# Causal masks on VectorE, first data in four transfers, norm epsilon in the aggregate, rows in two halves

### What does this kernel compute?

```python
def attn0(x, Wq, Wk, Wv, Wo):            # 16 heads of 16
    q, k, v = proj(Wq), proj(Wk), proj(Wv)
    scores = einsum('bhqd,bhkd->bhqk', q, k) * scale
    w = where(tril(ones((T, T))), relu(scores + 0.1), 0.0)
    w = w / (sum(w, -1, keepdims=True) + 1e-6)
    return merge(einsum('bhqk,bhkd->bhqd', w, v)) @ Wo.T

def ffn0(x):                             # 256 -> 1024 -> 256
    h = fwht(x * SU_ug) / 64
    h = silu(h @ W_gate.T * s_gate) * (h @ W_up.T * s_up)
    return (fwht(h * SU_dp) / 64) @ W_down.T * s_down

# attn1: 32 query and 8 key heads of 64, rms norm of q and k, rope,
#        softmax over the last 64 keys; ffn1: plain silu gate
x = layernorm(x + attn0(x)); x = layernorm(x + ffn0(x))
x = layernorm(x + attn1(x)); x = layernorm(x + ffn1(x))

def layernorm(x):                        # eps 1e-5
    return (x - mean(x)) / sqrt(var(x) + eps)
```

### What was edited?

The first data (keys' weights, input, queries' weights) come in four transfers, two for each half of the contraction: what the queries need (224 KB), then the rest (288 KB). The bf16 matmuls of the mask are gone; both masks are products with 0 and 1 on VectorE. The aggregate of a norm's statistics takes in a constant record that carries epsilon, so that the separate addition goes. The normed own rows of layers 0 to 2 (but not of layer 1, which is only centred) are written in two halves, and the first transpose waits for the first half alone. All eight lists of steps and the banks are new; 8 matmuls of zeros stand at the start in place of 12.

```diff
-WARM = (12, 5)
+WARM = (8, 5)
...
             for kb in range(KB):
-                load(first[:, kb], f"first_{kb}", dram["first"][:, kb])
+                load(first[:, kb, early_at:], f"first_q{kb}", dram["first"][:, kb, early_at:])
+                load(first[:, kb, 0:early_at], f"first_k{kb}", dram["first"][:, kb, 0:early_at])
...
-                if kb == TT - 1:
-                    pe.wait_ge(mask0_set, 2)
-                    for o, _ in banks:
-                        nc.tensor.matmul(o[:, 0:2 * n], eye[:],
-                                         later_keys[:].rearrange("p (a q) -> p a q", a=1).to_broadcast([P, 2, P]),
-                                         start=True, stop=False, skip_group_check=True)
...
                 if kb == TT - 2:
                     pe.wait_ge(masked, m + 1)
+                if kb == TT - 1:
+                    pe.wait_ge(own_masked, m + 1)
...
             def xt_first(w, kb):
 
-                emptied(pe, ("y", 0, w))
+                if w and kb == 0:
+                    pe.wait_ge(rows_half, 1)
+                else:
+                    emptied(pe, ("y", 0, w))
...
-                nc.vector.tensor_copy(eye[:], ident).then_inc(mask0_set, 1)
-                nc.vector.tensor_scalar(later_keys[:], tri, -1.0, MASKED, ALU.add, ALU.mult).then_inc(mask0_set, 1)
...
+            def mask_own(m):
+
+                emptied(dve, *[("scores0", m, TT - 1, g) for g in range(4)])
+                w = wt[:, m, TT - 1, :, :, HALO:NA].rearrange("p g a q -> p (g a) q")
+                nc.vector.tensor_tensor(w, w, tri.rearrange("p (a q) -> p a q", a=1).to_broadcast([P, 8, OWN]),
+                                        ALU.mult).then_inc(own_masked, 1)
+
+            def mask_halo(m):
+
+                load_wait(dve, "early")
+                emptied(dve, *[("scores0", m, TT - 2, g) for g in range(4)])
+                w = wt[:, m, TT - 2, :, :, 0:HALO].rearrange("p g a q -> p (g a) q")
+                nc.vector.tensor_tensor(w, w, tri_halo.rearrange("p (a q) -> p a q", a=1).to_broadcast([P, 8, HALO]),
+                                        ALU.mult).then_inc(masked, 1)
...
-                    link(nc.vector.bn_stats(stats[:], ps[:, 7, 0:C]))
-                    link(nc.vector.bn_aggr(mv[:, 1, :], stats[:]))
+                    link(nc.vector.bn_stats(stats[:, 0, :], ps[:, 7, 0:C]))
+                    nc.vector.bn_aggr(mv[:, 1, :], stats[:].rearrange("p h s -> p (h s)")).then_inc(ln_var, 1)
...
-                nc.vector.tensor_scalar(var_eps[:, w:w + 1], mv[:, w, 1:2], LN_EPS, None, ALU.add).then_inc(ln_var, 1)
...
                 o, done = take(dve, ("y", layer, w))
-                nc.vector.tensor_scalar(rows[w], o[:, 0:C if w else P], mv[:, w, 0:1], rstd[:, w:w + 1],
+                cut = P if w and layer < 3 else 0
+                if cut:
+                    nc.vector.tensor_scalar(rows[w][:, 0:cut], o[:, 0:cut], mv[:, w, 0:1], rstd[:, w:w + 1],
+                                            ALU.subtract, ALU.mult).then_inc(rows_half, 1)
+                nc.vector.tensor_scalar(rows[w][:, cut:], o[:, cut:C if w else P], mv[:, w, 0:1], rstd[:, w:w + 1],
                                         ALU.subtract, ALU.mult).then_inc(done, 1)
...
+            for tile, at in ((stats, 1), (stats_halo, 2)):
+                nc.gpsimd.memset(tile[:, at, 2:3], LN_EPS * C).then_inc(eps_set, 1)
```

Of TensorE's list in the front, the beginning and the end (the projections, and what stands around the Hadamard products):

```diff
-    ("k0", 0, 0), ("q0", 0, 0), ("k0", 1, 0), ("q0", 0, 1), ("k0", 0, 1), ("q0", 1, 0), ("q0", 1, 1), ("k0", 1, 1),
+    ("q0", 1, 0), ("q0", 0, 0), ("k0", 0, 0), ("q0", 0, 1), ("k0", 1, 0), ("k0", 0, 1), ("q0", 1, 1), ("k0", 1, 1),
...
-    ("prep_down", 0), ("at0", 0), ("at0", 1), ("wo0", 0, 0), ("wo0", 1, 0), ("wo0", 0, 1), ("wo0", 1, 1),
-    ("prep_down", 1), ("prep_down", 2), ("prep_down", 3), ("xt_first", 0, 0), ("xt_first", 1, 1), ("xt_first", 1, 0),
-    ("hada", 1), ("hada", 0),)
...
+    ("at0", 0), ("at0", 1), ("wo0", 0, 0), ("wo0", 1, 0), ("wo0", 0, 1), ("wo0", 1, 1), ("prep_down", 0),
+    ("prep_down", 1), ("xt_first", 0, 0), ("xt_first", 1, 0), ("xt_first", 1, 1), ("prep_down", 2), ("hada", 1),
+    ("hada", 0), ("prep_down", 3),)
```

More of the change, by code:

```diff
@@ L58 @@
 FRONT_BANKS = {
[L59 to L62, removed]
+    "q0": (4, 5),
+    "k0": (3, 2),
+    "v0": (5, 2),
+    "scores0": (((1, 0, 3, 4), (1, 3, 0, 4), (3, 0, 4, 5), (2, 1, 0, 3)), ((4, 5, 2, 1), (0, 4, 5, 2), (5, 2, 1, 3), (1, 3, 0, 4))),
     "turn0": (5, 4),
     "at0": (5, 4),
-    "xt_first": ((5,), (4, 2)),
+    "xt_first": ((3,), (5, 2)),
@@ L66 @@
     "hada": (4, 5),
-    "prep_down": (3, 5, 4, 3),
+    "prep_down": (5, 4, 1, 3),
 }
-RING = (0, 1, 2, 3, 5, 4)
+RING = (0, 2, 1, 5, 4, 3)
 PV_ORDER = (0, 1, 2, 3)
 FRONT_TENSOR = (
[5 rows of a table removed]
-    ("prep_down", 1), ("prep_down", 2), ("prep_down", 3), ("xt_first", 0, 0), ("xt_first", 1, 1), ("xt_first", 1, 0),
-    ("hada", 1), ("hada", 0),)
-FRONT_SCALAR = (
[L83 to L87, removed]
@@ L89 @@
-FRONT_VECTOR = (
[L90 to L94, removed]
[5 rows of a table added]
@@ new lines @@
+    ("prep_down", 1), ("xt_first", 0, 0), ("xt_first", 1, 0), ("xt_first", 1, 1), ("prep_down", 2), ("hada", 1),
+    ("hada", 0), ("prep_down", 3),)
+FRONT_SCALAR = (
+    ("k0", 0), ("q0", 1), ("relu", 0, 0, 0), ("relu", 0, 0, 2), ("v0", 0), ("relu", 0, 3, 0), ("relu", 0, 3, 2),
+    ("relu", 1, 0, 0), ("relu", 1, 0, 2), ("relu", 0, 2, 0), ("relu", 0, 2, 2), ("relu", 0, 1, 0), ("relu", 0, 1, 2),
+    ("relu", 1, 2, 0), ("relu", 1, 2, 2), ("relu", 1, 1, 0), ("relu", 1, 1, 2), ("relu", 1, 3, 0), ("relu", 1, 3, 2),
+    ("out_sums", 0), ("seed_first", 0), ("out_sums", 1), ("seed_first", 1), ("preload", "silu"), ("at0", 0),
+    ("at0", 1), ("sign_down", 0), ("sign_down", 1), ("xt_first", 1), ("sign_down", 2), ("hada", 0), ("sign_down", 3),)
@@ new lines @@
+FRONT_VECTOR = (
+    ("constants",), ("q0", 0), ("k0", 1), ("relu", 0, 0, 1), ("relu", 0, 0, 3), ("relu", 0, 3, 1), ("relu", 0, 3, 3),
+    ("relu", 1, 0, 1), ("relu", 1, 0, 3), ("mask_own", 0), ("relu", 0, 2, 1), ("relu", 0, 2, 3), ("mask_halo", 0),
+    ("v0", 1), ("relu", 0, 1, 1), ("relu", 0, 1, 3), ("relu", 1, 2, 1), ("relu", 1, 2, 3), ("mask_halo", 1),
+    ("relu", 1, 1, 1), ("relu", 1, 1, 3), ("relu", 1, 3, 1), ("relu", 1, 3, 3), ("mask_own", 1), ("turn0", 0),
+    ("turn0", 1), ("ln_stats", 0, 0), ("ln_stats", 0, 1), ("ln_rows", 0, 0), ("ln_rows", 0, 1), ("xt_first", 0),
+    ("xt_first", 1), ("hada", 1),)
@@ L96 @@
 FRONT_GPSIMD = (
[L97 to L100, removed]
+    ("tree_piece", 0, 3), ("tree_piece", 0, 1), ("tree_piece", 0, 0), ("tree_piece", 0, 2), ("tree_piece", 1, 2),
@@ L102 @@
+    ("tree_piece", 1, 1), ("tree_piece", 1, 0), ("tree_piece", 1, 3), ("tree_piece", 2, 1), ("tree_piece", 2, 0),
+    ("tree_piece", 2, 2), ("tree_piece", 2, 3), ("ln_stats", 0, 0), ("ln_stats", 0, 1), ("scale_down", 0),
+    ("scale_down", 1), ("scale_down", 2), ("scale_down", 3),)
 PV_GROUPS = [(0, 1), (2, 3), (4, 5), (6,), (7,)]
 BANKS = {
-    "xt": (4, 5),
-    "k1": (4, 5),
+    "xt": (6, 5),
+    "k1": (6, 5),
     "v1": (6, 7),
-    "turn_k": (2, 5),
-    "q1": (6, 3, 6, 4, 6, 5, 5, 4),
@@ L109 @@
-    "sums_q": (2, 5, 5, 4, 6, 5, 6, 6),
-    "turn_p": (4, 6, 5, 5, 6, 5, 6, 4),
-    "pv1": (6, 5, 5, 6, 6),
+    "turn_k": (1, 2),
+    "q1": (4, 3, 4, 5, 6, 5, 5, 5),
+    "sums_q": (5, 6, 4, 4, 6, 4, 6, 4),
+    "turn_p": (4, 6, 6, 6, 6, 5, 6, 4),
+    "pv1": (4, 6, 5, 6, 6),
 }
@@ L116 @@
     ("halo_down", 0), ("halo_down", 1), ("halo_down", 2), ("halo_down", 3), ("halo_down", 4), ("halo_down", 5),
[4 rows of a table removed]
-    ("turn_p", 2), ("scores1", 5), ("sums_q", 6), ("turn_p", 3), ("out1", 0), ("scores1", 6), ("sums_q", 7),
-    ("pv1", 1), ("out1", 1), ("scores1", 7), ("turn_p", 4), ("turn_p", 5), ("out1", 2), ("out1", 3), ("turn_p", 6),
-    ("pv1", 2), ("pv1", 3), ("turn_p", 7), ("out1", 4), ("out1", 5), ("pv1", 4), ("out1", 6), ("out1", 7),)
[3 rows of a table added]
+    ("turn_p", 0), ("sums_q", 4), ("scores1", 3), ("sums_q", 5), ("turn_p", 1), ("q1", 7), ("sums_q", 6),
[4 rows of a table added]
 SCALAR_ORDER = (
[L126 to L129, removed]
+    ("xt", 1), ("squares_k", 1), ("xt", 0), ("squares_q", 0), ("squares_q", 1), ("squares_k", 0), ("squares_q", 2),
+    ("turn_k", 1), ("turn_k", 0), ("squares_q", 3), ("v1", 1), ("squares_q", 4), ("exps", 0), ("squares_q", 5),
+    ("exps", 1), ("v1", 0), ("squares_q", 6), ("turn_p", 0), ("exps", 2), ("turn_p", 1), ("seed", 1),
+    ("squares_q", 7), ("exps", 3), ("pv1", 0), ("turn_p", 2), ("exps", 4), ("turn_p", 3), ("exps", 5), ("pv1", 1),
     ("exps", 6), ("turn_p", 4), ("turn_p", 5), ("exps", 7), ("turn_p", 6), ("pv1", 2), ("pv1", 3), ("turn_p", 7),
@@ L133 @@
 VECTOR_ORDER = (
[L134 to L138, removed]
@@ L139 @@
-    ("eps_q", 6), ("rope_q", 7), ("probs", 4), ("bounds", 6), ("eps_q", 7), ("probs", 5), ("bounds", 7),
```

(98 more changed lines are left out.)

### What does the profiler show before the change?

One profiled execution on the slowest core, in us unless ns is written; L12 is line 12 of the kernel. 1 busy time (PEld: TensorE's weight loads), 2 busy tenths in 40 slices (PEclk: granted clock), 3 DMA queues, 4 the chain that ended last, 5 costly groups with the idle time before them and its releaser, 6 DMA issues.

```text
span 117.2 us, 2692 instructions; the slowest of 8 cores (114.2 to 117.2 us)
## 1 busy us (share of the span) xinstructions
PE 103.8 (89%) x999; PEld 74.5 (64%) x999; DVE 57.0 (49%) x194; ACT 54.9 (47%) x159; POOL 46.3 (40%) x55
## 2 busy tenths in 40 slices
PE   6879999938999779999999997999999999499950
PEld 2235664414645369999658576787877887299920
DVE  5003536433254612243356999999897502322131
ACT  4004354533673652212615173999999846121100
POOL 1000069999920980000014989985663000100010
PEclk9999999999999999999999999999999999999999
DMA  1899899999999998200000000000000000000001
GB/s 21 196 282 316 268 358 316 318 342 333 338 324 350 305 364 322 87 0 0 0 0 0 6 0 0 0 6 3 6 3 6 3 0 0 0 6 0 0 0 45
DMA packets 2461, 14.41 MB, mean 123 GB/s; under 512 B 272, under 2 KB 656, under 8 KB 1296
## 3 DMA queue, kind: packets, MB, share of 16 engines
q1 hardware_dynamic: 2448, 14.24, 38.0%
HBM read 14.11 MB, written 0.13 MB: 122 GB/s over the span
## 4 chain that ended last, share of the span: by engine, by line
PE 53%; issue 15%; DMA 11%; POOL 8%; DVE 6%; ACT 2%; SPq 2%; POOLq 1%; DVEq 0%; ACTq 0%
DMA down_tree<-in_down 11%; PE psum L533 9%; POOL down_tree L1106 7%; PE psum L663 6%; PE psum L567 4%; PE psum L648 4%; PE psum L625 3%; PE psum L519 3%; DVE scores_bounded L1061 3%; PE psum L634 3%; PE psum L436 3%; PE psum L544 2%; PE psum L553 2%; SPq L692 2%; PE psum L578 2%
## 5 line engine op out<-in xcount | busy, mean ns | idle before, releaser
L1119 POOL TENSOR_TENSOR ln_rstd<-ln_var_eps,minus_half 128x1 f32<-128x1 f32 x6 | 3.3, 550 | 46.7 <-DVE ln_var_eps L949 46.7
L1106 POOL TENSOR_TENSOR down_tree<-down_tree 128x512 f32<-128x512 f32 x12 | 15.0, 1272 | 14.9 <-DMA down_tree<-in_down 14.7
L761 ACT ACTIVATE weights_t<-psum,minus_threshold 128x384 f32<-128x384 f32 (+1 forms) x16 | 8.1, 553 | 10.2 <-PE psum L421 10.2
L849 ACT ACTIVATE probs<-scores_bounded,minus_max 128x128 f32<-128x128 f32 x32 | 12.5, 393 | 0.0
L533 PE MATMUL psum<-x_t_hadamard,ug 128*128 128x192 f32 x64 | 11.5, 328 | 0.4 <-ACT x_t_hadamard L799 0.4
L924 DVE TENSOR_SCALAR weights_t<-psum 128x384 f32<-128x384 f32 (+1 forms) x16 | 7.6, 519 | 8.6 <-PE psum L421 8.5
L533 PEld LDWEIGHTS psum<-x_t_hadamard,ug 128*128 128x128 f32 x64 | 10.6, 190 | 1.0 <-ACT x_t_hadamard L799 0.7
L1061 DVE CUSTOM_DVE_ANT_0 scores_bounded<-psum,tables,rms_inverse_q 128x128 f32<-128x128 f32 x32 | 9.3, 345 | 1.2 <-PE psum L625 0.9
L1149 POOL TENSOR_TENSOR rms_inverse_q<-sums_q,minus_half 128x4 f32<-128x4 f32 x8 | 8.2, 1030 | 3.1 <-DVE sums_q L1052 3.1
L567 PEld LDWEIGHTS psum<-x_t_layer,w_q 128*128 128x128 f32 x64 | 7.9, 191 | 1.7 <-issue 1.5
L567 PE MATMUL psum<-x_t_layer,w_q 128*128 128x128 f32 x64 | 8.8, 281 | 0.0
(11 more groups left out here) (138 smaller groups left out, 199.2 us busy)
## 6 DMA issues: line engine op xcount, KB each, us to landing
ug<-in_ug SPq DMA_DIRECT2D x2, 1024.0 KB, 15.8
w_q<-in_w_q SPq DMA_DIRECT2D x2, 1024.0 KB, 24.2
w_out<-in_wout SPq DMA_DIRECT2D x1, 2048.0 KB, 31.9
ug<-in_ug SPq DMA_DIRECT2D x1, 2048.0 KB, 16.6
x_t_and_w_qk<-in_first SPq DMA_DIRECT2D x2, 512.0 KB, 6.8
down_tree<-in_down SPq DMA_DIRECT2D x1, 1024.0 KB, 12.6
w_kv<-in_w_kv SPq DMA_DIRECT2D x1, 1024.0 KB, 20.5
down<-in_down SPq DMA_DIRECT2D x1, 1024.0 KB, 32.4
```

The costliest lines, as they stand in the source:

```text
L761: nc.scalar.activation(wt[:, m, kb, g, :, NA - n:NA], o[:, 0:2 * n].rearrange("p (a q) -> p a q", a=2), ACT.Relu, bias=bias0[:]).then_inc( ...
L849: e = nc.scalar.activation(pr[:, u % 3, r, :], sm[:, u % 3, r, :], ACT.Exp, bias=negm[:, u, r:r + 1], scale=-1.0, accum_out=psum1[:, u, r: ...
L1106: nc.gpsimd.tensor_tensor(o[:, :, z, :, cols], a[:, :, 0, :, cols], a[:, :, 1, :, cols], ALU.subtract if z else ALU.add).then_inc(tree_don ...
```

### How long did it take before?

| what | value |
| --- | --- |
| time, median of 3 runs | 119.03 us (118.60 to 131.54) |
| profiled execution | 118.94 us, span of its slowest core 117.2 us |
| spans of the 8 cores | 114.2 to 117.2 us |
| granted TensorE clock | 0.991 to 1.000 |
| busy: PE, DVE, ACT, POOL | 89%, 49%, 47%, 40% |
| chain that ended last | PE 53%, issue 15%, DMA 11%, POOL 8%, DVE 6% |

### Faster or slower?

The edit cost 2.0% of the run time.

The changed kernel takes 121.13 us as the median of 4 runs (121.01 to 121.43). The ratio of its time to the kernel before is 1.0199, 95% interval 1.0152 to 1.0246: slower by 2%, where 2.6% faster was forecast. The comparison uses the undisturbed runs of before alone (118.60 and 119.03 us); its other runs took over 131 us.

A forecast was written before the change was run, and what follows sets the result against it. The prediction took TensorE's chain (89% busy) as the bound. It summed 2.0 (first attention) + 0.4 (start) + 0.9 + 0.2 (norms) - 0.4 (preparation) = 3.1 us off 119.0, giving 115.9 us, range 114.4 to 117.9.

The forecast's parts named there:

- The bound: Whole kernel: one long chain led by TensorE, 89% busy; a wait taken off it shortens the time unless another grows.
- the price of the masks: VectorE in the first attention: 0.65 us per halo mask (512 elements), 1.2 us per own mask (1024), 3.7 us in all.
- 2.0 us won in the first attention: First attention: net gain from moving both masks to VectorE, after charges for delays.
- 3.0 us of waits and mask matmuls gone: TensorE, first attention: 1.76 us idle for the halo mask plus 1.2 us of bf16 mask products removed.
- 1.0 us of delays behind VectorE: First attention: 0.6 us charged at the last own mask before the last product, 0.4 us for smaller delays.
- The wait for the halo mask: First attention: TensorE idle 1.76 us because GpSimd reached the mask late behind its additions; counted as removed.
- The start: First data and projections: query parts come ahead, so less is left after the last transfer; 0.4 us won.
- the two added issues: Start: two more transfer issues push back the loads behind them; allowed for within the start's 0.4 us gain.
- The epsilon addition: Norms: the separate addition cost 0.23 us on the path of four norms; its removal wins 0.9 us.
- 0.9 and 0.2 won: Norms: 0.9 us from dropping the epsilon addition; 0.2 us over two norms from halved rows starting a transpose earlier.
- 0.4 charged for the preparation: Downs' preparation: loses its place in an idle stretch, one piece now behind the Hadamard products; 0.4 us lost.
- The second attention: Second attention: its new order of steps was counted as zero, with 1 us either way.

### Why was the prediction wrong?

**The bound was right, the price of the masks was not.** The forecast took TensorE's chain as the bound and counted 2.0 us won in the first attention: 3.0 us of waits and mask matmuls gone, against 1.0 us of delays behind VectorE, whose masks it priced at 0.65 and 1.2 us from the lengths of other passes. Measured, the first attention became 1.33 us longer on the mean of the cores (19.21 to 20.54). This is the step that failed, and the main cause of the slower kernel: VectorE's masks and GpSimd's tree of additions, which the forecast priced as if each ran alone, held each other up and cost the attention 1.9 us. The prices hold for a VectorE alone: 0.69 and 1.22 us. But the passes they came from read PSUM, and the masks read two operands in SBUF, while GpSimd runs the tree of additions with two operands there as well. Beside the tree the last own mask took 2.04 or 2.05 us in 19 of 23 cases and 2.16 to 2.19 in the others, the first up to 2.34, a halo mask up to 1.81, and a tree piece up to 2.35 instead of 1.27. TensorE waited 1.17 us ahead of the last scores (core 5) and 1.41 us ahead of the last product. With the tree left out the masks took 0.69 and 1.22 us, the two waits 0.18 and 0.58 us, the attention 18.61 us, and the kernel 0.9998 of the time before; with the old masks put back, the attention took 18.71 us and the kernel 0.9985 of the time before. In both of these traces the first feed-forward network took 1.1 us longer on the mean (18.0 against 16.9), at a granted clock of 0.81 to 0.86 on cores 0 to 3 from 45 to 50 us. That may hide a part of the gain in their times; the attention was over by then.

The Trainium skill, "SBUF — State Buffer", section "Who interferes with whom", says that VectorE and GpSimd share one pair of SBUF ports, that a VectorE instruction with two SBUF inputs contends with a GpSimd instruction that reads SBUF, and that the later one is blocked until the other ends. The traces agree: at times the mask is long (2.04 us), at times the tree piece (2.35), and the passes of VectorE that read PSUM kept their 0.55 us for 384 elements beside the tree.

**The gain was too large even without the overlap.** With the masks at their own lengths the attention was 0.6 us shorter than before (18.61 against 19.21), where 2.0 us was forecast, and the new order with the old masks gave 0.5 of it. On the core whose rows the forecast used it was 1.4 us (19.98 to 18.54).

**The wait for the halo mask was a core's own.** The forecast took TensorE's 1.76 us wait from the slowest core as if all had it. On core 0 it was 0.76 us:

```profile
25.31 0.86 PE L436 MATMUL psum<-weights_t,v_and_ones 128*32 128x192 f32 x16 [0.76 <-POOL weights_t L1114]
```

On cores 3 and 7, where GpSimd's tree began at 12.4 and 12.3 us and not at 13.8 to 15.6, there was none; their attention took 18.36 and 18.35 us. The mean over the eight cores is 0.90 us, about half of what was counted.

**The start gained nothing and mostly lost.** 0.4 us was counted as won by taking the queries' part first. TensorE did begin earlier, at 4.44 us on core 7, but it needs the last part for the keys, and with four transfers that landed at 8.9 to 9.5 us on the mean of the cores in five traces, with two at 7.8 to 8.0 in three. The first scores came 1.05 us later in the first trace of the changed kernel and 0.64 in the second. Over all readable traces they came at 11.4 to 12.2 us with four transfers (five traces) and at 11.15 and 11.40 us with two, so how much of the start's loss is the transfers' is not settled. With two transfers and 12 matmuls of zeros in the changed kernel the ratio to before fell to 1.0082 (1.004 to 1.0124), with the zeros alone to 1.0107 (1.0048 to 1.0166). The forecast named the two added issues as delaying the loads behind them; it did not count that they also delay the last of the first data: its issue begins at 2.09 us and not at 1.16. That is 0.93 us of some 1.2 between the means; what makes the remainder was not tried. On core 7 of the first trace the clock of 0.50 behind the wait added 1.6 us (3.89 against 2.28), which made it the slowest core at 119.2 us; the next, core 4, took 119.1 with a clock of 1.00 there.

**The norms gave less apiece, but more together.** The epsilon addition was priced at 0.23 us a norm by the start of its row to the start of the next; without it the stretch from aggregate to GpSimd shrank by 0.16 (0.45 to 0.29). Around the first norm and the Hadamard products the stage shrank by 0.65 us, the moved preparation of the down weights included. The first feed-forward network with the norm behind it gave 0.10 us and the last two norms 0.09 and 0.15. Together that is 0.99 us, where the forecast had 0.7 net: 0.9 and 0.2 won, and 0.4 charged for the preparation. What each part gave in the 0.65 was not taken apart.

**The second attention was not neutral.** From its first key product to the statistics behind it, it took 39.17 us against 38.78, 0.39 us more with no mask or transfer near it. The forecast counted it as zero, with 1 us either way, so this lies within what it allowed. It took what the later norms gave. Which step of the new order costs it was not tried.

Put together on the mean of the cores: +1.05 at the start, +1.9 by the overlap of VectorE and GpSimd, -0.6 by the order of the front and the masks without the overlap, -0.65 behind it, 0.05 in the rest, 1.8 us in all; the slowest core, which sets the time, lost 2.0.

### What carries over to other kernels?

Before you move an elementwise product to VectorE, look at where its two inputs lie and what GpSimd does at that moment: price it by a row of the same kind (two inputs in SBUF) with the neighbour running. A wait read on the slowest core is worth what it costs on all of them, since another core takes its place. Splitting the first transfer helps only what needs its first part; ask when the last part lands, for whatever needs all of it. And look at what the clock did in each trace before a ratio near 1 is read as nothing won or lost.

### What was not expected of the hardware?

- VectorE and GpSimd in SBUF at once: an own mask of 1024 elements took 1.22 us alone and up to 2.34 beside the tree (the last one of a core 2.04 or 2.05 in 19 of 23 cases), a tree piece 1.27 and up to 2.35.
- The granted clock fell to 0.50 not only in waits for data. With 12 matmuls of zeros, cores 0 and 5 had it behind the small transposes and waits at the attention's end, and from the first transpose of the sums to the feed-forward network's first matmul they took 12.0 us where the other cores took 10.74. Core 0 (window in us, its length, PE busy, granted clock, DMA share, GB/s):

```profile
34.00:36.00 2.00, 1.43 (x9) 1.00 1.01 360
36.00:38.00 2.00, 2.00 (x9) 0.77 0.89 279
38.00:40.00 2.00, 2.00 (x3) 0.50 1.13 385
```
